# Reordered ScalarE copies, earlier table loads, padded feed-forward columns and unread products in an early-fusion embedding kernel

### What does this kernel compute?

```python
B, S = x.shape                               # text: 64, 77; D = 192
for _ in range(2):
    q, k, v = jnp.split(h, 3, axis=-1)
    ...
    o = jnp.einsum('bhqk,bkhd->bqhd', attn, V).reshape(B, S, D)
    t = batchnorm(h + o, g1, b1)
    h = batchnorm(t + (t @ Wf + bf), g2, b2)
...
h = tokens(image) ++ text                    # 1 + 196 + 77 = 274 rows a sample
h = h + (attention(layernorm(h)) @ Wo) * sigmoid(layernorm(h) @ Wg)
h = h + switch_moe(layernorm(h), ln_w, w_router, wi, wo)
```

### What was edited?

Six things are changed. (1) In the fusion stage ScalarE copies the low half of oT between the two copies of the high half of xT, and TensorE waits for the second of these one group of matmuls later. (2) The twelve tables of the fusion stage get their buffers outside the stages and are loaded in the text stage, behind the patches of image pair 43. (3) The second column group of the feed-forward weights is padded with zeros from 64 to 128 columns, and its product is written to all 128 partitions; the unread products of the text layers (`keep_busy`) read these weights and grow from 384 to 512 columns. (4) ScalarE takes out the image pair that precedes the feed-forward after its first two steps instead of ahead of them, and TensorE waits for that only at its third step. (5) TensorE runs four products that nobody reads at the head of the fusion stage and six in its first turn. (6) It runs six more at the head of the expert stage.

```diff
@@ -111,7 +111,7 @@
         wqk = S.sb("wqk", [128, 3, 128])
         qk_bias = S.sb("qk_bias", [128, 2, 3])
         wv = S.sb("wv", [128, D])
-        wf = S.sb("wf", [128, 2, D])
+        wf = S.sb("wf", [128, 2, 2 * D0])
         vecs = S.sb("vecs", [128, 5, 2])
 
         hqk = S.sb("hqk", [128, 2, 2 * TXT])
@@ -213,7 +213,20 @@
             sp.wait_ge(cleared, 2)
             for par in range(2):
                 sp.dma_start(hv[SLICE:SLICE + 1, par, :], io["ones"]).then_inc(loaded, 16)
-            for u in range(1, IPAIRS):
+            for u in range(1, IPAIRS - LATE):
+                load_patches(u)
+            f_posb, f_bias, f_wq, f_wk, f_wv, f_wg, f_wo, f_wr, f_lnw, f_mask, f_rank, f_tnum = weights
+            sp.dma_start(f_posb[:], io["pos_emb"]).then_inc(weights_in, 16)
+            sp.dma_start(f_bias[:], io["tok_bias"]).then_inc(weights_in, 16)
+            for t, n in ((f_wq, "a_wq"), (f_wk, "a_wk"), (f_wv, "a_wv"), (f_wg, "a_wg")):
+                sp.dma_start(t[:], io[n]).then_inc(weights_in, 16)
+            sp.dma_start(f_wo[:], io["a_wo"].rearrange("(k p) n -> p k n", p=128)).then_inc(weights_in, 16)
+            sp.dma_start(f_wr[:], io["w_router"]).then_inc(weights_in, 16)
+            sp.dma_start(f_lnw[:], io["ln_w"].partition_broadcast(CH)).then_inc(weights_in, 16)
+            sp.dma_start(f_mask[:], io["mask"]).then_inc(weights_in, 16)
+            sp.dma_start(f_rank[:], io["rank"]).then_inc(weights_in, 16)
+            sp.dma_start(f_tnum[:], io["tnum"].partition_broadcast(EXP)).then_inc(weights_in, 16)
+            for u in range(IPAIRS - LATE, IPAIRS):
                 load_patches(u)
 
         @block.gpsimd
@@ -365,16 +378,22 @@
 
                 u = IPAIRS - LATE + 3 * layer
                 take_image(u, ps_q)
-                take_image(u + 1, ps_pt[:, 1, :])
                 act.wait_ge(aff1_ready, layer + 1)
-                with act.Fori(0, FSTEPS // 4) as j:
+
+                def map_step(q, par):
+                    act.wait_ge(u_made, layer * FSTEPS + q + 1)
+                    act.activation(tb[:, par, 0, :], h[:, 0, ds(q * FCOL, FCOL)], ACT.Identity,
+                                   scale=aff1[:, 0, 0:1], bias=aff1[:, 1, 0:1])
+                    act.activation(tb[0:D1, par, 1, :], h[0:D1, 1, ds(q * FCOL, FCOL)], ACT.Identity,
+                                   scale=aff1[0:D1, 0, 1:2], bias=aff1[0:D1, 1, 1:2]).then_inc(t_ready, 1)
+
+                for q in range(4):
+                    if q == 2:
+                        take_image(u + 1, ps_pt[:, 1, :])
+                    map_step(q, q)
+                with act.Fori(1, FSTEPS // 4) as j:
                     for par in range(4):
-                        q = 4 * j + par
-                        act.wait_ge(u_made, layer * FSTEPS + q + 1)
-                        act.activation(tb[:, par, 0, :], h[:, 0, ds(q * FCOL, FCOL)], ACT.Identity,
-                                       scale=aff1[:, 0, 0:1], bias=aff1[:, 1, 0:1])
-                        act.activation(tb[0:D1, par, 1, :], h[0:D1, 1, ds(q * FCOL, FCOL)], ACT.Identity,
-                                       scale=aff1[0:D1, 0, 1:2], bias=aff1[0:D1, 1, 1:2]).then_inc(t_ready, 1)
+                        map_step(4 * j + par, par)
                 if layer == 0:
                     take_image(u + 2, ps_s[:, 0, :])
             for q in range(2):
@@ -430,7 +449,7 @@
             def keep_busy(n):
 
                 for _ in range(n):
-                    pe.matmul(ps_pt[:, 1, 0:2 * D], ident[:], wf[:].rearrange("p c d -> p (c d)"), start=True, stop=True)
+                    pe.matmul(ps_pt[:, 1, 0:4 * D0], ident[:], wf[:].rearrange("p c d -> p (c d)"), start=True, stop=True)
 
             def scores(k):
                 t = slice((k % 2) * TXT, (k % 2 + 1) * TXT)
@@ -512,16 +531,17 @@
                 image_rows(u, ps_q)
                 pe.wait_ge(exp_done, (layer + 1) * BATCH)
                 image_rows(u + 1, ps_pt[:, 1, :])
-                pe.wait_ge(image_copied, u + 2)
                 with pe.Fori(0, FSTEPS // 4) as j:
                     for par in range(4):
                         pe.wait_ge(t_ready, layer * FSTEPS + 4 * j + par + 1)
+                        if par == 2:
+                            pe.wait_ge(image_copied, u + 2)
                         lo, hi = tb[:, par, 0, :], tb[:, par, 1, :]
                         first, second = F_PS[par]
                         pe.matmul(first[:, 0:FCOL], wf[:, 0, 0:D0], lo, start=True, stop=False)
                         pe.matmul(first[:, 0:FCOL], wf[:, 1, 0:D0], hi, start=False, stop=True)
-                        pe.matmul(second[0:D1, 0:FCOL], wf[:, 0, D0:D], lo, start=True, stop=False)
-                        pe.matmul(second[0:D1, 0:FCOL], wf[:, 1, D0:D], hi, start=False, stop=True).then_inc(f_ready, 1)
+                        pe.matmul(second[:, 0:FCOL], wf[:, 0, D0:2 * D0], lo, start=True, stop=False)
+                        pe.matmul(second[:, 0:FCOL], wf[:, 1, D0:2 * D0], hi, start=False, stop=True).then_inc(f_ready, 1)
                 if layer == 0:
                     pe.wait_ge(u_made, layer * FSTEPS + FSTEPS - 3 + 4)
                     image_rows(u + 2, ps_s[:, 0, :])
@@ -639,7 +659,7 @@
     engine.sem_inc(sem, 1)
 
 
-def fusion_phase(nc, io, out, txt, txt_aff, ident, image_dram, rows_dram, table_dram, run, wo_low, wo_high, expert_i, offs_i, sems):
+def fusion_phase(nc, io, out, txt, txt_aff, ident, image_dram, rows_dram, table_dram, run, wo_low, wo_high, expert_i, offs_i, weights, weights_in, sems):
 
 
     with ExitStack() as ctx:
@@ -647,21 +667,10 @@
         S.sem = lambda name: sems.sem(f"f_{name}")
         image = S.sb("image", [CH, 2, 2, D])
         tx = S.sb("tx", [128, 2, TXT])
-        posb = S.sb("pos_bias", [CH, 2, D])
-        bias = S.sb("bias", [CH, 2, D])
-        wq = S.sb("wq", [128, 2, DIM])
-        wk = S.sb("wk", [128, 2, DIM])
-        wv = S.sb("wv", [128, 2, DIM])
-        wg = S.sb("wg", [128, 2, D])
-        wo = S.sb("wo", [128, DIM // 128, D])
-        wr = S.sb("wr", [128, 2, RW])
-        lnw = S.sb("lnw", [CH, D])
-        mask = S.sb("mask", [CH, SEQ])
+        posb, bias, wq, wk, wv, wg, wo, wr, lnw, mask, rank, tnum = weights
         tri = S.sb("tri", [CH, CH], BF16)
         ones = S.sb("ones", [CH, CH], BF16)
-        rank = S.sb("rank", [CH, NC_, EXP])
         minus_half = S.sb("minus_half", [CH, NC_])
-        tnum = S.sb("tnum", [EXP, TILES])
         rows0 = S.sb("rows0", [1, TILES])
         cnt, cnt_diag = S.sb("cnt", [EXP, EXP]), S.sb("cnt_diag", [EXP, EXP])
         cnt_p, cnt_i, nt_i = S.sb("cnt_p", [EXP, 1]), S.sb("cnt_i", [EXP, 1], I32), S.sb("nt_i", [EXP, 1], I32)
@@ -755,19 +764,9 @@
                 for n in range(2):
                     sp.dma_start(image[1 - n:1 - n + IMG // 2, p2, n, :], image_v[ds(b, 1), n, :, :].rearrange("b t n -> (b t) n")).then_inc(image_in[p2], 16)
 
-            sp.dma_start(posb[:], io["pos_emb"]).then_inc(loaded, 16)
-            sp.dma_start(bias[:], io["tok_bias"]).then_inc(loaded, 16)
             sp.wait_ge(image_clear, 1)
             for b in range(2):
                 load_image(b, b)
-            for t, n in ((wq, "a_wq"), (wk, "a_wk"), (wv, "a_wv"), (wg, "a_wg")):
-                sp.dma_start(t[:], io[n]).then_inc(loaded, 16)
-            sp.dma_start(wo[:], io["a_wo"].rearrange("(k p) n -> p k n", p=128)).then_inc(loaded, 16)
-            sp.dma_start(wr[:], io["w_router"]).then_inc(loaded, 16)
-            sp.dma_start(lnw[:], io["ln_w"].partition_broadcast(CH)).then_inc(loaded, 16)
-            sp.dma_start(mask[:], io["mask"]).then_inc(loaded, 16)
-            sp.dma_start(rank[:], io["rank"]).then_inc(loaded, 16)
-            sp.dma_start(tnum[:], io["tnum"].partition_broadcast(EXP)).then_inc(loaded, 16)
             sp.wait_ge(made, MADE)
             sp.dma_start(table_dram.rearrange("(p n) o -> p (n o)", p=128), pad_ids[:]).then_inc(filled, 16)
 
@@ -920,10 +919,11 @@
                 if a:
                     act.wait_ge(xT_turned, i + 1)
                     act.activation(xT[0:D1, p2, 1, 0:SEQ], B[6][0:D1, 0:SEQ], ACT.Copy)
-                    act.activation(xT[D1:128, p2, 1, 0:SEQ], B[6][0:D1, 0:SEQ], ACT.Copy).then_inc(xT_hi, 1)
                 if b2:
                     act.wait_ge(oT_turned, i - 1)
                     act.activation(oT[:, 0, 0:SEQ], B[1][:, 0:SEQ], ACT.Copy).then_inc(oT_ready, 1)
+                if a:
+                    act.activation(xT[D1:128, p2, 1, 0:SEQ], B[6][0:D1, 0:SEQ], ACT.Copy).then_inc(xT_hi, 1)
                 if b1:
                     act.wait_ge(kt_turned, i)
                     act.activation(kt[:], B[0][0:CH, :].rearrange("p (c n) -> p c n", c=2), ACT.Copy).then_inc(kt_ready, 1)
@@ -934,6 +934,12 @@
 
         @block.tensor
         def _(pe):
+            def keep_busy(n):
+
+                for _ in range(n):
+                    pe.matmul(B[7][:], ident[:], txt[:, 0, 0:512], start=True, stop=True)
+
```

(36 more changed lines are left out.)

### What does the profiler show before the change?

How to read it: one execution, slowest core, us unless ns; L and a number is a source line. 1 busy time by engine, 2 the same in 40 slices (tenths; PEclk the granted TensorE clock), 3 DMA queues, 4 the chain that set the end, 5 groups by cost and what they waited for, 6 DMA issues and landing times. The chain is left out here.

```text
span 2767.0 us, 83322 instructions
## 1 busy us (share of the span) xinstructions
PE 2638.3 (95%) x31036; PEld 2288.3 (83%) x31036; DVE 1686.4 (61%) x4771; ACT 1045.7 (38%) x2855; POOL 1407.8 (51%) x2075
## 2 busy tenths in 40 slices
PE   8999999999959999999999999999949999999998
PEld 8988885788638888888888888888749999999998
DVE  2108996799647877787778778778733333333332
ACT  1116664566434444444444544444301111111111
POOL 4404441344204676667667666766644444444443
PEclk9999999999979999999999999999959999999999
DMA  8970000000010111121121111111125555555563
GB/s 257 262 216 1 0 0 29 4 0 0 7 38 27 56 43 53 56 64 49 52 64 55 50 56 56 39 52 47 49 79 194 196 193 190 194 200 195 193 191 101
DMA packets 152495, 249.63 MB, mean 90 GB/s; under 512 B 47659, under 2 KB 112184, under 8 KB 152242
## 3 DMA queue, kind: packets, MB, share of 16 engines
q1 hardware_dynamic: 90530, 101.62, 12.8%
q10 hardware_dynamic: 35360, 99.89, 10.8%
q0 software_dynamic: 26352, 44.60, 4.7%
HBM read 185.06 MB, written 65.69 MB: 91 GB/s over the span
## 5 line engine op out<-in xcount | busy, mean ns | idle before, releaser
L1410 POOL DMA_INDIRECT out<-m_ob,m_ids x153 | 158.5, 1036 | 342.2 <-DVE m_ob L1545 337.1
L1533 DVE TENSOR_SCALAR m_hidT<-m_u 128x384 f32<-128x384 f32 x153 | 85.3, 557 | 277.0 <-PE m_u L1495 277.0
L1443 ACT ACTIVATE m_hidT<-m_u 128x384 f32<-128x384 f32 x153 | 75.1, 491 | 473.4 <-PE m_u L1495 473.4
L1489 PE MATMUL m_u<-m_xa,m_wi 128*128 128x128 f32 x1836 | 231.2, 276 | 1.3 <-ACT m_xa L1447 1.3
L1489 PEld LDWEIGHTS m_u<-m_xa,m_wi 128*128 128x128 f32 x1836 | 225.9, 193 | 2.2 <-issue 2.2
L855 POOL DMA_INDIRECT expert_table<-f_tid_i,f_slot x192 | 193.4, 1008 | 58.5 <-issue 53.3
L841 POOL TENSOR_TENSOR f_rs<-f_ve,f_minus_half 99x3 f32<-99x3 f32 x64 | 55.3, 864 | 282.7 <-DVE f_ve L1240 282.7
L1020 PE MATMUL f_quad<-f_wv,f_xT 128*99 128x256 f32 (+1 forms) x768 | 196.8, 391 | 0.0
L571 DVE TENSOR_REDUCE t_top<-t_scores 77x12 f32<-77x924 f32 x128 | 140.6, 1098 | 85.5 <-PE t_scores L440 85.5
L1545 DVE SCALAR_TENSOR_TENSOR m_ob<-m_y,m_rows 128x192 f32<-128x192 f32 x153 | 63.9, 418 | 197.1 <-PE m_y L1507 197.1
L864 POOL TENSOR_SCALAR f_ob<-f_rt 99x192 f32<-99x192 f32 x192 | 173.5, 914 | 18.0 <-DVE f_rt L1295 15.1
(11 more groups left out here) (278 smaller groups left out, 6983.1 us busy)
## 6 DMA issues: line engine op xcount, KB each, us to landing
m_wi<-in_wi ACTq DMA_DIRECT2D x153, 576.0 KB
t_patches<-in_patches SPq DMA_DIRECT2D x49, 768.0 KB, 5.2
token_rows<-f_rt SPq DMA_DIRECT2D x64, 150.0 KB
token_rows<-f_rt SPq DMA_DIRECT2D x64, 148.5 KB
image_rows<-t_image ACTq DMA_DIRECT2D x49, 192.0 KB, 5.2
f_image<-image_rows SPq DMA_DIRECT2D x128, 73.5 KB
token_rows<-f_rt SPq DMA_DIRECT2D x64, 116.7 KB
out<-f_ob SPq DMA_DIRECT2D x64, 74.2 KB
```

The costliest lines, as they stand in the source:

```text
L1410: pool.indirect_dma_start(out=out.rearrange("b t n -> (b t) n"), out_offset=bass.IndirectOffsetOnAxis(ap=idt[:, p:p + 1], axis=0), in_=ob[ ...
L1489: pe.matmul(ps_u[f // HC][:, c * TILE:(c + 1) * TILE], wi[:, w, f * 128:(f + 1) * 128], xa[:], start=(c == 0), stop=False, skip_group_chec ...
```

### How long did it take before?

| what | before |
|---|---|
| median time of three runs | 2771.67 us (2770.77 to 2775.4) |
| profiled execution: its time, its span | 2768.78 us, 2767.0 us |
| PE (TensorE) busy | 2638.3 us, 95% of the span |
| DVE (VectorE) busy | 1686.4 us, 61% |
| ACT (ScalarE) busy | 1045.7 us, 38% |
| POOL (GpSimd) busy | 1407.8 us, 51% |
| 790 to 800 us: PE, POOL busy, granted clock, DMA | 0.00 us, 3.03 us, 0.50, 209 GB/s |
| 800 to 810 us: PE, POOL busy, granted clock, DMA | 1.81 us, 1.25 us, 0.50, 39 GB/s |
| 2050 to 2060 us: PE busy, granted clock, DMA | 0.00 us, 0.50, 197 GB/s |

### What was expected?

TensorE was taken to bound the kernel, busy 2638.3 of 2767.0 us. Feed-forward 10.5, image pair 4.9, fusion loop 12, fusion head 10, unread products -1 sum to 36 us off 2771.7: 2735 us, range 2719 to 2752.

### What happened to the run time?

New time over old: 0.9883, so faster.

The changed kernel takes 2740.75 us (median of 4 runs, 2736.12 to 2744.28) against 2772.23 us for the one before: 31.5 us less, a ratio of 0.9883 (95% interval 0.9871 to 0.9895). The forecast was 2735 us, between 2719 and 2752.

What follows compares the result with a forecast made beforehand.

Steps and rivals of the forecast that it cites:

- Feed-forward steps: Feed-forward: padding the 64-column group avoids the exposed weight load at width changes; 0.33 us over 32 steps, 10.5 us.
- The doubt about VectorE: Feed-forward: with padding, VectorE's four operations a step may become the limit, so 0.33 us a step was taken, not 0.36.
- Image pair: Start of the two feed-forwards: taking the image pair out later removes TensorE's start wait, 4.9 us.
- Fusion loop: Fusion loop: one copy less ahead of oT recovers most of TensorE's wait and the weight-load queue's 17.7 us; 12 us.
- a later wait may absorb part: Fusion loop: caveat that another wait later could take part of the oT copy's gain; 12 us was forecast.
- The feared other path: Fusion loop: second xT copy, behind oT, holds TensorE 0.3 us in 64 turns (19 us); part of slower case, slower 0.03.
- the rival: Fusion loop, old-order run: reordering won its full 12 us, something else took half back; 10 to 14 us slower; no chance given.
- Fusion head: Fusion head: the 21.1 us wait ends on the last table; loading tables earlier saves half, 10 us.
- Half remains: Fusion head: stage change, GpSimd's clears and table fill remain of the 21.1 us wait; half taken as gain, 10 us.
- Unread products: Fusion and expert heads: added products may lift the clock, worth 1 us; text stage: 512-column fillers cost 1 to 2 us.
- both signs: Unread products: a gain of 1 us from the clock at the heads, a loss of 1 to 2 us from longer text-stage fillers.

### Why was the prediction right, and where its terms were off?

The forecast was 36 us, from 2771.7 to 2735 us; measured were 31.5 us. The range held, and all parts moved the way they were expected to. There is no single cause. With each part undone by itself the kernel was slower by 9.1 us (padded columns), 8.8 us (tables fetched early), 6.6 us (order of ScalarE's copies) and 4.2 us (added unread products); the later removal of the image pair was read from the traces only, 4.9 us. The sum, 33.6 us, is close to the whole. That the total came so near is in part luck: the fusion loop was forecast about twice too high, and the unread products, forecast at a loss of 1 us together with the longer fillers, came to a gain of nearly 2 us (4.2 less 2.5).

**Feed-forward steps: right, and the mechanism is shown.** The forecast took 0.33 us from each of 32 steps, for the exposed weight load at each change between 128 and 64 columns, 10.5 us. It called the 0.42 and 0.47 us distances between starts; they are the idle time ahead of a load, and the sum does not use them. The step fell from 2.41 to 2.07 us, 0.34 us. With narrow columns put back alone the gaps of 0.42 and 0.47 us ahead of the weight loads returned, and 9.1 us. That is net of the unread products of the text layers, which the padding lengthened. The doubt about VectorE came to nothing: its four operations of a step fit in 2.07 us. The Trainium skill states in TensorEngine Tiling (Array Packing), Key Properties, that changing the tiling mode drains the engine. The 0.17 us at each of the two changes in a step fit that, if the 64-column group counts as another mode, which no run here shows.

The two feed-forwards together are 13.7 us shorter in the trace, more than 32 x 0.34 = 10.9 us. The rest is clock: before, their first products ran while the granted clock was low (0.83 between 740 and 750 us, two products of 1.40 and 1.23 us at the start of layer 0), and after, the low stretch (0.83 between 430 and 440 us and between 720 and 730 us) has ended before them.

**Image pair: right.** The start waits of 4.9 us were to vanish. They fell to 0.9 us, and from the first image product behind the sample loop to the first feed-forward product it is 1.6 us less in layer 0 and 3.3 us less in layer 1. Of the latter 1.2 us are the first image products, which took 5.86 us before and 4.62 us after. No run undid this part alone.

**Fusion loop: the term that was mis-sized.** The forecast was 12 us from moving oT one copy forward, "but a later wait may absorb part". The loop gained 6.0 us between the traces, and undoing the order alone cost 6.6 us (4.3 us by the loop in its trace). The wait of 10.1 us for oT did go, but TensorE then waited 15.1 us, 42 times, for the normalised rows. The feared other path, a wait for the second xT copy in every turn, did not appear: TensorE waits for it once, 1.0 us, at the head of the stage.

The gain is lost late, and not in every turn. For sixteen turns, up to 1143 us, the turn takes 18.19 us against 18.57 with the old order, and TensorE does not wait for the normalised rows. Then GpSimd gets VectorE's result 0.36 us late, once:

```profile
1161.62 0.86 POOL L840 TENSOR_TENSOR f_rs<-f_ve,f_minus_half 99x3 f32<-99x3 f32 x1 [4.36 <-DVE f_ve L1249]
```

From there on nearly every turn takes 18.60 us, and TensorE waits 0.3 us in each for the normalised rows. All eight kernels have this late result in the same turn. Without GpSimd's multiplications the next turn took 17.85 us and made up for it; the four kernels with the new order and all of GpSimd's work (the changed one, and those with narrow columns, with late tables or without the added unread products) never come back. That the late result sets the slow turns off is read from the order in time, and no run tests it. GpSimd in one turn of the slow stretch (start us, us, idle before):

```profile
1209.90 1.38 POOL L826 TENSOR_TENSOR f_rs<-f_ve,f_minus_half 99x3 f32<-99x3 f32 x1
...
1212.51 0.91 POOL L835 TENSOR_TENSOR f_rms<-f_ms,f_minus_half 99x3 f32<-99x3 f32 x1
1217.41 0.86 POOL L840 TENSOR_TENSOR f_rs<-f_ve,f_minus_half 99x3 f32<-99x3 f32 x1 [4.00 <-DVE f_ve L1249]
...
1218.78 1.41 POOL L848 TENSOR_TENSOR f_rt<-f_h,f_ln 99x576 f32<-99x576 f32 x1
1220.39 1.11 POOL L854 DMA_INDIRECT expert_table<-f_tid_i,f_slot  x1 [0.21 <-issue]
...
1224.07 2.84 POOL L863 TENSOR_SCALAR f_ob<-f_rt 99x192 f32<-99x192 f32 x3
1226.99 1.40 POOL L866 TENSOR_TENSOR f_ob<-f_ob,f_rt 99x576 f32<-99x576 f32 x1
1228.49 1.38 POOL L826 TENSOR_TENSOR f_rs<-f_ve,f_minus_half 99x3 f32<-99x3 f32 x1
```

and in one turn of the fast stretch of the same execution:

```profile
1099.23 1.38 POOL L826 TENSOR_TENSOR f_rs<-f_ve,f_minus_half 99x3 f32<-99x3 f32 x1
...
1113.33 2.51 POOL L863 TENSOR_SCALAR f_ob<-f_rt 99x192 f32<-99x192 f32 x3
1115.92 1.40 POOL L866 TENSOR_TENSOR f_ob<-f_ob,f_rt 99x576 f32<-99x576 f32 x1
1117.42 1.38 POOL L826 TENSOR_TENSOR f_rs<-f_ve,f_minus_half 99x3 f32<-99x3 f32 x1
```

The turns are 1228.49 - 1209.90 = 18.59 us and 1117.42 - 1099.23 = 18.19 us. In both, GpSimd stands still only in short gaps between its own instructions and once, 4.00 us, while VectorE scales the rows with GpSimd's result and measures the next sample. The same work takes it longer in the slow stretch: its three multiplications take 2.84 instead of 2.51 us, and another small operation (`f_ms`) 0.40 instead of 0.34. That is the 0.4 us of the turn. Why they take longer was not tested; what has moved is where they lie against VectorE's work. As GpSimd has nothing to spare, making TensorE ready earlier cannot shorten such a turn.

Busy time does not show it. Between 1010 and 1900 us GpSimd is busy for 69% of the time and VectorE for 82%, and yet GpSimd is the one with no slack, because the 4.00 us, in which VectorE works on its result, belong to its cycle.

That the cap lies with GpSimd is shown by four kernels. With its three multiplications left out the changed kernel took 2720.6 us, 20.2 us less, its typical turn is 18.20 us to the end, and its waits for the normalised rows fell from 42 to 2. There the new order of the copies was worth 22.7 us (2743.33 against 2720.6) instead of 6.6. With the old order, leaving the multiplications out shortened the loop by 0.3 us. Two accounts stay open: whether the length of GpSimd's work holds the slow turn, or the delay of VectorE's small addition (below), which vanished with the multiplications. So the rival, that the reordering won more and slower operations took a part back, is not refuted; the sixteen fast turns speak for it.

A sign of this stood in the profile before: GpSimd waited for VectorE about 4.0 us in each of 48 turns, 192.7 us, and had only 7.2 us of other waits for VectorE. The 4.0 us alone are no sign, since they are there in every kernel (197.9 us in the one without the multiplications); the missing second wait is.

**Fusion head: right in kind, 10 us forecast for the tables.** The trace shows 6.8 us gained at the head: from the last feed-forward product to the first transposition of normalised rows it was 28.2 us before and is 21.4 us in the changed kernel, 21.0 in the kernel without unread products. In the latter 14.2 us of the wait of 21.1 us are still there; it ends on ScalarE's first text rows and no longer on a table. "Half remains" should have been two thirds. With the tables put back alone the kernel was 8.8 us slower, more than the trace of the whole change shows. The tables' delay then stood between the two sets of unread products, and the second set ran slower (7.3 instead of 5.4 us) and ended 9.1 us later behind the last feed-forward product.

**Unread products: both signs right, sizes too small.** The forecast had 1 us gained by the clock at two heads, and 1 to 2 us lost to longer fillers in the text layers (the unread products there, 512 instead of 384 columns). At the expert head 2.3 us were gained; without the added products the first twelve products there took 2.90 instead of 1.58 us. In the fusion stage the kernel without them took 3.2 us more. In the text layers the fillers cost 1.1 us in layer 0 and up to 1.4 us in layer 1. The sample loops of the two traces differ by another 1.7 and 0.2 us, less than kernels with the same text stage differ by at the same point (up to 2.5 us).

### What carries over to other kernels?

When a change takes away an engine's wait, look for the next cycle through the same turn: an engine that waits for one partner by the same amount in every turn and has no other wait has nothing to spare, whatever its busy share says. Test it by leaving out work of that engine under both forms of the change; here the same edit was worth 0.3 us with the old order and 17.8 us with the new one. Look at all turns and not at one: here sixteen turns had the whole gain, and nearly all later ones had none of it. Keep one column width within a tight sequence of float32 products: a product of the second group takes 0.68 us with 64 columns and with 128, and padding it with zeros saved 0.34 us of 2.41 in each step.

### What did the hardware show that was not expected?

VectorE's addition of epsilon to three numbers a row (99 x 3 values) took 548 ns on average before the change and 1225 ns after it, between 1010 and 1900 us, though the instruction is the same. VectorE and GpSimd in the changed kernel (start us, us):

```profile
1208.45 1.38 DVE L1206 TENSOR_TENSOR f_ve<-f_mv,f_eps 99x3 f32<-99x3 f32 x1
```

```profile
1208.40 1.40 POOL L866 TENSOR_TENSOR f_ob<-f_ob,f_rt 99x576 f32<-99x576 f32 x1
```

The small addition begins 0.05 us behind GpSimd's large one and ends with it, at 1209.8 us. In the fast stretch it begins 0.70 us behind it and again ends with it:

```profile
1116.62 0.72 DVE L1206 TENSOR_TENSOR f_ve<-f_mv,f_eps 99x3 f32<-99x3 f32 x1
```

Where it does not meet the large one, as in every turn of the kernel without GpSimd's multiplications, it takes 0.16 us. The Trainium skill states in SBUF — State Buffer, Who interferes with whom, that an addition of VectorE with both inputs in SBUF contends with GpSimd's reads; the rows agree with it. VectorE is busy 27 us longer in all (1713.5 against 1686.4); this line alone makes (1225 - 548) ns x 48 = 32 us in the stretch shown.

It was not tried what this costs by itself, and the trace lets it be much. GpSimd's next operation needs this sum but was itself busy until 1209.80, so GpSimd loses no more than 0.1 us by it there. But VectorE's own next work starts 1.2 us later, and that work ends in the result for which GpSimd waits 4.00 us. GpSimd's result was ready at 1211.28 us, 0.45 us before VectorE took it up at 1211.73, so without the held addition VectorE could have begun up to 0.45 us earlier, about what a slow turn loses (0.4 us). To move this addition away from GpSimd's large one, with all of GpSimd's work in place, is the run that is missing.
